# A cubic spline basis rebuilt from folded distances, and the engines that form it

## What was changed

The four shifted arguments are now folded by three `Abs` passes on ScalarE, which then also makes a linear piece (BS) and a square (W2). VectorE combines them in three operations in place of the former ones, with the opposite sign; the weights' scales take the sign up. ScalarE also makes the number of the knot interval (C16), for which the mask now compares with 1536 plus the group. GpSimd's two products are gone: the low half SL is made on VectorE. The clamp to -8 and 8, a VectorE operation of its own in each chunk, is now part of the operations that bring the transposed inputs and the hidden values out of PSUM; the former is moved from ScalarE to VectorE. TT has two slots. The order of a round on VectorE and the places of the transposes on TensorE are changed as well. The removed functions stand in the listing above and are left out of the diff.

```diff
...
+    def first(u, ch):
+
+        return isinstance(u, int) and no(u, ch) == 0
+
+    def clamp_x(dve, u, part):
+
+        dve.wait_ge(xt_done, 2 * u + part + 1)
+        if not (isinstance(u, int) and u == 0):
+            dve.wait_ge(c_ready, no(u - 1, A if part == 0 else BB) + 1)
+        nc.vector.tensor_scalar(xt[:, part, :], PX[:, 0:UN], 8.0, -8.0, ALU.min, ALU.max).then_inc(xt_ready, 1)
+
+    def combine(dve, u, ch):
+
+        n, s = no(u, ch), slot(ch)
+        dve.wait_ge(w_ready, n + 1)
+        nc.vector.scalar_tensor_tensor(BS[:, :, :], TT[:, s, :, :], -1.0, BS[:, :, :], ALU.mult, ALU.max)\
+          .then_inc(q_ready, 1)
+        dve.wait_ge(q_ready, n + 1)
+        nc.vector.tensor_tensor(BS[:, :, :], BS[:, :, :], W2[:, :, :], ALU.mult).then_inc(m_ready, 1)
+        dve.wait_ge(m_ready, n + 1)
+        nc.vector.scalar_tensor_tensor(BS[:, :, :], TT[:, s, :, :], 4.0, BS[:, :, :], ALU.subtract, ALU.add)\
+          .then_inc(e_ready, 1)
+
+    def low_part(dve, u, ch):
+
+        n, s = no(u, ch), slot(ch)
+        dve.wait_ge(hi_ready, n + 1)
+        nc.vector.tensor_tensor(SL[:, s, :, :], BS[:, :, :], SH[:, s, :, :], ALU.subtract).then_inc(lo_ready, 1)
 
...
     def mask(dve, u, ch, g):
...
-        to = gB[:, g:g + 1] if ch == BB else 4.0 * g
+        to = gB[:, g:g + 1] if ch == BB else MARK + g
         nc.vector.tensor_scalar(E[:, s, 1, 4 * g:4 * g + 4, :], C16[:, s, :, :], to, None, ALU.is_equal).then_inc(masked, 1)
...
     def hidden(dve, u):
...
         dve.wait_ge(l1_done, u + 1)
+        if not (isinstance(u, int) and u == 0):
+            dve.wait_ge(c_ready, no(u, 3) + 1)
         for m in range(MC):
-            nc.vector.tensor_scalar(hid[:, m, :], L1[m][:, 0:UN], w1_unscale[:, m:m + 1], None, ALU.mult)\
-              .then_inc(hid_ready, 1)
+            nc.vector.tensor_scalar(hid[:, m, :], L1[m][:, 0:UN], limit[:, m:m + 1], nlimit[:, m:m + 1],
+                                    ALU.min, ALU.max).then_inc(hid_ready, 1)
...
     def dve_round(dve, front, back):
 
-
-        if front:
-            front_1(dve, *front)
+        whole = back and groups(back[1]) == 4
         if back:
             expand(dve, *back, 0)
-        if front:
-            front_2(dve, *front)
-        if back:
             expand(dve, *back, 1)
         if front:
-            front_3(dve, *front)
-            if after(*front):
-                clamp(dve, *after(*front))
-        if back and groups(back[1]) == 4:
+            combine(dve, *front)
+            if front[1] == MC - 1 and not (isinstance(front[0], int) and front[0] == UNITS):
+                hidden(dve, front[0])
+        if whole:
             expand(dve, *back, 2)
         if front:
-            front_4(dve, *front)
-        if back and groups(back[1]) == 4:
+            low_part(dve, *front)
+        if whole:
             expand(dve, *back, 3)
 
 
...
+    def act_fold(act, u, ch):
+
+        n, s = no(u, ch), slot(ch)
+        if isinstance(ch, str):
+            act.wait_ge(xt_ready, 2 * u + (1 if ch == A else 2))
+            src, scale = xt[:, 0 if ch == A else 1, :], INV_H
+        else:
+            act.wait_ge(hid_ready, MC * (u - 1) + ch + 1)
+            src, scale = hid[:, ch, :], slope[:, ch:ch + 1]
+        if not (isinstance(u, int) and n < 2):
+            act.wait_ge(e_ready, n - 1)
         for r in range(4):
-            ins = nc.scalar.activation(TT[:, r, :], Y[:, :], ACT.Identity, bias=rbias[:, r:r + 1], scale=INV_H)
-        ins.then_inc(t_ready, 1)
+            ins = nc.scalar.activation(TT[:, s, r, :], src, ACT.Abs, bias=fold_bias[:, r:r + 1], scale=scale)
+        ins.then_inc(f_ready, 1)
+        act.wait_ge(f_ready, n + 1)
+        nc.scalar.activation(TT[:, s, :, :], TT[:, s, :, :], ACT.Abs, bias=steps[:, 0:1]).then_inc(a_ready, 1)
 
     def act_chunk(act, u, ch):
-        n = no(u, ch)
-        act.wait_ge(d_ready, n + 1)
-        nc.scalar.activation(TT[:, :, :], TT[:, :, :], ACT.Abs).then_inc(a_ready, 1)
+
+        n, s = no(u, ch), slot(ch)
         act.wait_ge(a_ready, n + 1)
-        nc.scalar.activation(P2[:, :, :], TT[:, :, :], ACT.Square, bias=two[:, :], scale=-1.0).then_inc(sq_ready, 1)
-        act.wait_ge(q_ready, n + 1)
-        if not (isinstance(u, int) and n == 0):
+        nc.scalar.activation(TT[:, s, :, :], TT[:, s, :, :], ACT.Abs, bias=steps[:, 1:2], scale=3.0)\
+          .then_inc(t_ready, 1)
+        act.wait_ge(t_ready, n + 1)
+        if not first(u, ch):
             act.wait_ge(lo_ready, n)
-        nc.scalar.activation(Q2[:, :, :], QQ[:, :, :], ACT.Square, scale=2.0).then_inc(q2_ready, 1)
+        nc.scalar.activation(BS[:, :, :], TT[:, s, :, :], ACT.Identity, bias=steps[:, 2:3], scale=1.0 / 3.0)
+        nc.scalar.activation(W2[:, :, :], TT[:, s, :, :], ACT.Square, bias=steps[:, 3:4], scale=-1.0 / 3.0)\
+          .then_inc(w_ready, 1)
+        if isinstance(ch, str):
+            src, scale = xt[:, 0 if ch == A else 1, :], INV_H / 4.0
+        else:
+            src, scale = hid[:, ch, :], slope4[:, ch:ch + 1]
+        for r in range(4):
+            ins = nc.scalar.activation(C16[:, s, r, :], src, ACT.Identity, bias=mark_bias[:, r:r + 1], scale=scale)
+        ins.then_inc(c_ready, 1)
         if after(u, ch):
-            act_shift(act, *after(u, ch))
-        act.wait_ge(b_ready, n + 1)
-        nc.scalar.activation(SH[:, slot(ch), :, :], Q2[:, :, :], ACT.Copy).then_inc(hi_ready, 1)
-
-    def act_x(act, u, part):
-        act.wait_ge(xt_done, 2 * u + part + 1)
-        if not (isinstance(u, int) and u == 0):
-            act.wait_ge(y_ready, no(u - 1, A if part == 0 else BB) + 1 if not isinstance(u, int) or u > 1
-                        else part + 1)
-        nc.scalar.activation(xt[:, part, :], PX[:, 0:UN], ACT.Copy).then_inc(xt_ready, 1)
+            act_fold(act, *after(u, ch))
+        act.wait_ge(e_ready, n + 1)
+        nc.scalar.activation(SH[:, s, :, :], BS[:, :, :], ACT.Copy).then_inc(hi_ready, 1)
...
-    def pool_chunk(pool, u, ch):
...
 
-                nc.gpsimd.memset(rbias[:, r:r + 1], 7.5 - r).then_inc(const3, 1)
-            nc.gpsimd.memset(two[:, :], 2.0).then_inc(const3, 1)
+                nc.gpsimd.memset(fold_bias[:, r:r + 1], 1.5 - r).then_inc(const3, 1)
+                nc.gpsimd.memset(mark_bias[:, r:r + 1], MARK + (7.5 - r) / 4.0).then_inc(const3, 1)
+            for r, to in enumerate((-4.0, -6.0, -4.0, 1.0)):
+                nc.gpsimd.memset(steps[:, r:r + 1], to).then_inc(const3, 1)
...
                 pe_l1(pe, u, A)
-                pe_l1(pe, u, BB)
                 if not last_turn(u):
                     pe_x(pe, u + 1, 0)
-                pe_l2(pe, u, 0)
-                if not last_turn(u):
-                    pe_x(pe, u + 1, 1)
-                for m in range(1, MC):
+                pe_l1(pe, u, BB)
+                for m in range(MC):
...
-            dve.wait_ge(const3, 6)
+            nc.vector.tensor_scalar(slope[:, :], w1_unscale[:, :], INV_H, None, ALU.mult).then_inc(limits, 1)
+            nc.vector.tensor_scalar(slope4[:, :], w1_unscale[:, :], INV_H / 4.0, None, ALU.mult).then_inc(limits, 1)
+            nc.vector.reciprocal(nlimit[:, :], w1_unscale[:, :]).then_inc(limits, 1)
+            dve.wait_ge(limits, 3)
+            nc.vector.tensor_scalar(limit[:, :], nlimit[:, :], -8.0, None, ALU.mult).then_inc(limits, 1)
+            dve.wait_ge(limits, 4)
+            nc.vector.tensor_scalar(nlimit[:, :], nlimit[:, :], 8.0, None, ALU.mult).then_inc(limits, 1)
+            dve.wait_ge(limits, 5)
+            dve.wait_ge(const3, 13)
 
...
                     sums(dve, u - 2)
                 for m in range(1, MC):
-                    if m == MC - 1:
-                        hidden(dve, u)
                     dve_round(dve, (u, m), (u, m - 1))
+                    if m >= 2 and not last_turn(u):
+                        clamp_x(dve, u + 1, m - 2)
```

More of the change, by code:

```diff
@@ L342, in row_scale @@
                 if piece < MC:
-                    chain(nc.vector.tensor_scalar(w1_unscale[:, c], wpow[:, c], 1.0 / (6.0 * WSCALE), None,
+                    chain(nc.vector.tensor_scalar(w1_unscale[:, c], wpow[:, c], -1.0 / (6.0 * WSCALE), None,
                                                   ALU.mult))
@@ L346, in row_scale @@
                     nc.vector.tensor_scalar(p2col[0:HALF, piece - MC:piece - MC + 1], wpow[0:HALF, c],
-                                            1.0 / (6.0 * WSCALE), None, ALU.mult).then_inc(p2_ready, 1)
+                                            -1.0 / (6.0 * WSCALE), None, ALU.mult).then_inc(p2_ready, 1)
             def low_parts(piece, i):
@@ L1233, in spline_layers @@
     FN = 4 * UN
-    ROUND4 = 1.5 * 2.0 ** 25
+    MARK = 1536.0
     A, BB = "A", "B"
@@ L1239, in spline_layers @@
     E = sb("E", [128, 2, 2, CP, UN], F16)
[L1240 to L1243, removed]
+    TT = sb("TT", [128, 2, 4, UN], F32)
+    BS = sb("BS", [128, 4, UN], F32)
+    W2 = sb("W2", [128, 4, UN], F32)
     C16 = sb("C16", [128, 2, 4, UN], F16)
```

(58 more changed lines are left out.)

## What the kernel has to compute

```python
def bspline_basis(x, num_cp=16, degree=3, rmin=-4.0, rmax=4.0):
    h = (rmax - rmin) / (num_cp - degree)
    knots = rmin - degree * h + jnp.arange(num_cp + degree + 1, dtype=x.dtype) * h
    xe = x[..., None]
    b = ((xe >= knots[:-1]) & (xe < knots[1:])).astype(x.dtype)
    for d in range(1, degree + 1):
        ...
        b = (xe - t0) / (t1 - t0) * b[..., :-1] + (t2 - xe) / (t2 - t3) * b[..., 1:]
    return b

def kan_layer(x, w):
    return jnp.einsum('ndk,odk->no', bspline_basis(x), w)

h = kan_layer(h, w1)      # 192 -> 512, 16 basis values for each input
h = kan_layer(h, w2)      # 512 -> 192
```

## Where the time went without the edit

| what | before |
|---|---|
| median of 3 runs | 3140.21 us (3113.41 to 3157.06) |
| span of the profiled execution | 3126.2 us |
| TensorE (PE) busy | 2304.3 us, 74% |
| VectorE (DVE) busy | 2398.2 us, 77% |
| ScalarE (ACT) busy | 1431.5 us, 46% |
| GpSimd (POOL) busy | 979.5 us, 31% |
| chain that ended last | DVE 22%, POOL 12% (the product of L1530 alone 11%), issue 9%, ACT 4%, PE 2% |

### Its profile

The page is one execution under the profiler, slowest core; times in us unless marked ns, Lnnn a source line. Parts: engine busy times, 40 slices in busy tenths (PEclk is TensorE's granted clock), DMA queues, the critical chain, the costliest instruction groups (busy, mean ns, idle before and its releaser), DMA issues. The chain is left out here.

```text
span 3126.2 us, 50589 instructions
## 1 busy us (share of the span) xinstructions
PE 2304.3 (74%) x18416; PEld 1676.7 (54%) x18416; DVE 2398.2 (77%) x3292; ACT 1431.5 (46%) x2874; POOL 979.5 (31%) x587
## 2 busy tenths in 40 slices
PE   1122688979897879897838796978878687787856
PEld 1122576767676767676625554545545454554534
DVE  6982576767677767676757899888888889888886
ACT  4232475757565757565633333333333333333332
POOL 1333111111111111111013444445445443545444
PEclk9556796989688979688959998989889898998978
DMA  4454435263526363626220000000000000000000
GB/s 133 110 155 82 102 94 121 82 129 92 121 77 132 93 127 92 123 80 126 67 107 1 5 8 5 11 0 11 0 11 8 4 11 0 11 7 0 8 1 12
DMA packets 216610, 184.31 MB, mean 59 GB/s; under 512 B 19781, under 2 KB 212246, under 8 KB 215206
## 3 DMA queue, kind: packets, MB, share of 16 engines
q1 hardware_dynamic: 210289, 176.79, 23.5%
q0 software_dynamic: 4608, 4.66, 0.5%
q10 hardware_dynamic: 1525, 0.31, 0.1%
HBM read 105.74 MB, written 75.93 MB: 58 GB/s over the span
## 5 line engine op out<-in xcount | busy, mean ns | idle before, releaser
L1356 PE MATMUL L<-W2S,E 128*128 128x384 f16 x2112 | 629.8, 369 | 260.1 <-DVE E L1449 240.7
L1530 POOL TENSOR_TENSOR Q<-Q,QQ 128x1536 f32<-128x1536 f32 x66 | 432.1, 6547 | 509.0 <-ACT Q L1506 509.0
L1358 PE MATMUL L<-W2S,E 128*128 128x192 f16 x2112 | 570.6, 271 | 0.0
L806 ACT ACTIVATE PTH<-S 105x384 f16<-105x384 f32 (+1 forms) x960 | 333.0, 388 | 357.5 <-PE S L640 353.3
L640 PE MATMUL S<-ident,P 128*105 128x128 f32 (+1 forms) x2400 | 416.3, 307 | 94.1 <-ACT P L789 91.5
L1356 PEld LDWEIGHTS L<-W2S,E 128*128 128x128 f16 x2112 | 229.8, 109 | 463.1 <-DVE E L1449 266.9
L836 DVE TENSOR_REDUCE nmax<-S 128x1 f32<-128x525 f32 (+1 forms) x480 | 333.5, 695 | 180.9 <-PE S L628 162.2
L814 DVE SCALAR_TENSOR_TENSOR PTL<-S,PTH 105x640 f16<-105x640 f32 (+1 forms) x480 | 335.2, 698 | 152.9 <-ACT PTH L806 147.4
L640 PEld LDWEIGHTS S<-ident,P 128*105 128x105 f32 (+1 forms) x2400 | 327.4, 196 | 135.6 <-ACT P L789 75.4
L1335 PE MATMUL L<-E,W1S 128*128 128x384 f16 x1056 | 353.0, 334 | 45.2 <-DVE E L1449 45.2
L1336 PE MATMUL L<-E,W1S 128*128 128x384 f16 x1056 | 353.1, 334 | 0.0
(11 more groups left out here) (195 smaller groups left out, 4236.4 us busy)
## 6 DMA issues: line engine op xcount, KB each, us to landing
skew_dram<-U SPq DMA_DIRECT2D x96, 400.0 KB, 4.5
Z<-skew_dram SPq DMA_DIRECT2D x96, 400.0 KB, 3.5
QKS<-parts_dram SPq DMA_DIRECT2D x288, 98.4 KB, 5.0
parts_dram<-XP SPq DMA_DIRECT2D x24, 590.6 KB, 7.4
ST<-in_L_ffn_w_dram SPq DMA_DIRECT2D x4, 1536.0 KB, 18.8
ST<-in_L_ffn_w_dram SPq DMA_DIRECT2D x2, 3072.0 KB, 17.3
w_dram<-W2S SPq DMA_DIRECT2D x2, 3072.0 KB, 13.7
W2S<-w_dram SPq DMA_DIRECT2D x2, 3072.0 KB, 13.5
```

Source lines behind the costliest of these rows:

```text
L806: ins = nc.scalar.activation(turned_tile(PTH, n, m, j0, j1), turned_tile(S, n, m, j0, j1), ACT.Copy, scale=PSCALE)
L1356: nc.tensor.matmul(L2[:, o:o + 2 * D], E[:, m % 2, 0, k, t], w, start=(m == 0 and k == 0), stop=False)
L1358: last = nc.tensor.matmul(L2[:, o + D:o + 2 * D], E[:, m % 2, 1, k, t], W2S[:, :, m * CP + k, 0, :], start=False, stop=last_k)
L1530: nc.gpsimd.tensor_tensor(Q2[:, :, :], Q2[:, :, :], QQ[:, :, :], ALU.mult).then_inc(q3_ready, 1)
```

## A guess before measuring

VectorE was taken to bound the spline stage, with TensorE capping the gain: 31.5 us less a unit over 11 units is 345 us, 335 kept for the pipeline's ends, giving about 2805 us, range 2760 to 2885.

## Timing with the edit

Run time went down by 10.9%.

The changed kernel took 2800.06 us (median of 4 runs, 2785.55 to 2809.65); beside it the kernel before took 3135.39 us (median of 4). The medians lie 335 us apart. The ratio of the two times is 0.8909, 95% interval 0.8861 to 0.8957, so 10.9% less time; it isn't the quotient of the two medians, which would be 0.893. Of all runs reported here one counts as slow, that of 2786.91 us of the kernel without layer 1's third product; without it that kernel's median is 2747.22 us in place of 2748.32.

A forecast was written before the change was run, and what follows sets the result against it.

The forecast's parts named there:

- VectorE bounds the stage: Spline stage: VectorE sets the pace, busy for 118.8 us in 136 us against TensorE's 107.6 us.
- What VectorE loses: 10.7 us of passes and a 2.4 us wait in each chunk: VectorE, per chunk: operations of 3.34, 1.91, 0.95, 2.78 and 1.75 us go, plus the wait for GpSimd's product.
- The longer means are GpSimd's doing and go with its products: VectorE's float32 passes: means above 1.75 us belong to passes overlapping GpSimd's products, so the slowdown goes with them.
- What VectorE gains: four passes of 1.75 us: VectorE, per chunk: three combining operations and the low half are added, 7.0 us together.
- Waiting for the high half in the short round, 2 us a unit: Chunk B's short round: VectorE waits for ScalarE's high half, giving back an estimated 2 us a unit.
- VectorE would need 101 us: VectorE's need per unit of the spline stage after the change: about 101 us.
- TensorE caps the gain: Spline stage: TensorE's 97 us at full clock and E's two slots coupling both engines make a unit 103 to 104 us.
- ScalarE goes to about 70 us and stays off the path: ScalarE's work in the spline stage rises from 50 to about 70 us a unit without setting the pace.
- 31.5 us a unit over 11 units, less 10 us for the ends, 335 us in all: Whole spline stage: 31.5 us less a unit gives 345 us over 11 units, 335 kept after the pipeline's ends.
- serial hand-offs of 6 us in each chunk: Rival: ScalarE–VectorE hand-offs not hidden behind the expansion eat the gain: 3140 us, or 3180 if TensorE's clock falls.

## Afterwards

### Why the prediction was right

The forecast was 2805 us with a range of 2760 to 2885; 2800.06 us was measured. The main cause of the gain is that VectorE, which set the pace of the spline stage before and still sets it, has less to do and is no longer held up by GpSimd: a unit of six chunks went from 135.2 to 102.4 us, and the stage from 1527.6 to 1175.7 us.

One more kernel divides that. With the old basis and only GpSimd's two products moved to VectorE, a unit took 121.0 us and the kernel 3000.6 us. That is 154.5 of the stage's 351.9 us (44%). The rest, 197.4 us (56%), came with the new basis and the order and evacuations that belong to it: four float32 passes of 1.75 us a chunk in place of seven passes and the clamp, 11.2 us in all with GpSimd quiet. The order by itself wasn't tried alone, and neither was the new basis with both products on GpSimd, so the shares hold for the steps in this order.

Point by point:

- **VectorE bounds the stage.** Right for the steady units. One more VectorE pass of 1.75 us in each chunk cost the changed kernel 87 us, while leaving out a third of layer 1's matmuls brought only 2.7 us a unit. In the first unit TensorE sets the pace: VectorE waits 21.8 us there for layer 1, and with that third left out 6.4 us.
- **What VectorE loses: 10.7 us of passes and a 2.4 us wait in each chunk.** Right in sum. The changed kernel's unit has no such wait, and VectorE is busy for 97.4 us. The wait and the long mean of one of the passes (L1405, 2.78 us) are one cost and not two: 45 of the 66 products of GpSimd made VectorE wait 3.4 us, and 20 of the others stretched that pass by 3.2 us.
- **The longer means are GpSimd's doing and go with its products.** Right, and shown: a rounding pass that took 3.33 us on average beside GpSimd took 0.95 us with GpSimd quiet, and putting the low half back on GpSimd stretched single passes of the expansion from 0.95 to 3.86 us. The Trainium skill says in SBUF — State Buffer, "Who interferes with whom", that a VectorE instruction with two SBUF inputs contends with a GpSimd one that reads SBUF, and that in its two-port modes VectorE and GpSimd block each other fully instead of sharing. This case's trace agrees for both kinds: the blocked passes ended 0.81 and 1.61 us after GpSimd's, and they take 0.95 and 1.75 us alone.
- **What VectorE gains: four passes of 1.75 us.** Right: 1.749 to 1.758 us each.
- **Waiting for the high half in the short round, 2 us a unit.** Slightly too much: 1.55 us, once a unit.
- **VectorE would need 101 us.** It needs 99.7 us, as the kernel with a third of layer 1's matmuls left out shows, where VectorE no longer waits for TensorE.
- **TensorE caps the gain; its work at full clock is 97 us, the two slots of E (the buffer of the expanded basis) couple the engines, a unit takes 103 to 104 us.** Right in kind, a little too long. VectorE's 99.7 us is the larger part of the unit, and the coupling adds 102.4 - 99.7 = 2.7 us. The clock rose from 0.90 to 0.98 and TensorE was busy for 97.0 us. By the forecast's own scaling that is 95 us at full clock, so the agreement of the two figures of 97 is partly chance.
- **ScalarE goes to about 70 us and stays off the path.** Right: 73.2 of 102.4 us. Its passes over the hidden values take 0.69 us, those over the inputs 0.60 us.
- **31.5 us a unit over 11 units, less 10 us for the ends, 335 us in all.** The medians differ by 335 us, but the terms are off and the closeness is in part luck. Only nine of the eleven units run at the steady pace. They gained 33.2 us each, 299 us together. The ends weren't a loss but gave 53 us more: 42 us after the last hidden values are brought out, 11 us ahead of the first steady unit. So the stage gained 352 us in the profiled executions. Against that the profiled execution of the changed kernel entered the stage 34 us later than that of the kernel before, in code that did not change.

The strongest way in which the forecast could have failed, serial hand-offs of 6 us in each chunk, did not come about: ScalarE's passes run while VectorE expands the chunk before, and only once a unit, in the chunk of two groups, is VectorE left waiting, for 1.55 us.

An expectation ahead of one of the runs had a step wrong: that every float32 pass over 128x1536 costs 1.75 us when undisturbed. The passes with one input (rounding, minimum and add) take 0.95 us. For that reason the kernel with the old basis and no GpSimd products gained 134 us and not about 110.

### What to carry to other kernels

Before work is given to GpSimd to relieve VectorE, compare its duration with the VectorE pass that it replaces: here a product of 3.1 to 3.5 us held VectorE up by about 2.9 us in one of its passes, or by 3.2 to 3.4 us in a pass with two float32 inputs or in waiting for the product, to save it 1.75 us. Read the stretched pass from the two timelines side by side, since it appears as VectorE's busy time and no wait is listed. Where one engine bounds a stage and another is busy for 97 of 102 us, a further microsecond taken from the first can pay only until the other's work is reached. Here that is an estimated 102.4 - 97.0 = 5.4 us a unit at most, and it wasn't tried. Look at the first unit and the last apart from the steady ones: here another engine set the pace in the first, and the ends gave 53 of the stage's 352 us.

### What the runs showed of the hardware

VectorE's passes over 128x1536 from SBUF to SBUF, GpSimd quiet: 0.95 us with one float32 input (`TENSOR_SCALAR`), 1.75 us with two, 0.95 us with two float16 inputs, 0.55 us with one float16 input (0.61 us where the mask's number comes from a column of SBUF). A pass of the spline stage that lasted longer had a GpSimd instruction beside it, in the timelines of all six kernels.

ScalarE's time depends on whether bias and scale come from a column of SBUF. These are groups of after:

```profile
L1491 ACT ACTIVATE TT<-hid,fold_bias,slope 128x384 f32<-128x384 f32 x80 | 49.8, 693 | 0.0
...
L1494 ACT ACTIVATE TT<-TT,steps 128x1536 f32<-128x1536 f32 x30 | 47.3, 1577 | 1.0
...
L1500 ACT ACTIVATE TT<-TT,steps 128x1536 f32<-128x1536 f32 x29 | 45.3, 1562 | 0.0
L1518 ACT ACTIVATE SH<-BS 128x1536 f16<-128x1536 f32 x29 | 43.0, 1483 | 104.9 <-DVE BS L1400 104.9
...
L1491 ACT ACTIVATE TT<-xt,fold_bias 128x384 f32<-128x384 f32 x40 | 21.2, 600 | 0.0
```

Of the passes over 128x1536 the one without a column takes 1483 ns and those with a bias column 1561 to 1577 ns, 78 to 94 ns more. Of those over 128x384 with a bias column, a scale column adds 93 ns (600 to 693). The Trainium skill has this in ScalarE: Activation LUTs, "What ACT_TABLE_LOAD costs": each such operand adds about 93 ns. The trace agrees for the scale column, and for the bias column within 15 ns.

The stages ahead of the spline layers have the same instructions in all six kernels, yet the spline stage began between 1585.8 and 1632.2 us. The difference arises in attention. Its first reduction of scores starts at 331 to 335 us in all six, its last between 1553.9 and 1600.8 us. TensorE's granted clock goes with it: over 500 to 1600 us it was 0.88 in the execution that began the spline stage first, 0.84 in the next (the kernel before), and 0.80 in the last (the changed kernel). Which of the two brings about the other isn't shown. A difference of some 30 us between two single executions can come from there. For that reason the unit's length was the better measure here: the steady units of one execution lie within about 0.5 us of each other in the kernel before, and all but the first and the last of them within 0.06 us in the changed one.
